# Three PSUM banks for the score maxima and the small jobs of two attention layers, handed out by a table fixed at build time

## The diff under test

Banks 4, 5 and 7 become one pool. While the program is built, every maxima matmul and every job is given, in TensorE's program order, the bank whose booking runs out first; a maximum books its bank for 3 allocations after itself and a job for 5. Before writing, TensorE waits until the bank's previous user has been read: the reduction, if that was a maximum, or the taking of the job. A job still waits for the job before it as well. Nothing else moves; the readers take the same bank from the table.

```diff
+BANKS = (4, 5, 7)
...
         self.order = {}
+        self.bank, self.before = {}, {}
+        free, held = dict.fromkeys(BANKS, 0), {}
+
+        def take(use, lasts):
+
+            b = min(BANKS, key=free.get)
+            self.bank[use], self.before[use] = b, held.get(b)
+            held[b] = use
+            free[b] = len(self.bank) + lasts
+
         for g in self.span:
+            if self.step(g, A_MAX) is not None:
+                for f in range(2):
+                    take(("max", 2 * self.step(g, A_MAX) + f), 3)
             for job in self.jobs(g):
                 self.order[job] = len(self.order)
+                take(job, 5)
...
-        maxs = [ps[:, 4, :], ps[:, 5, :]]
-        misc = ps[:, 7, :]
-        misc_bf = misc.bitcast(BF16)
...
+            def bank_of(use):
+
+                last = layer.before[use]
+                if last and last[0] == "max":
+                    pe.wait_ge(z["mx_taken"], last[1] + 1)
+                elif last:
+                    pe.wait_ge(z["job_taken"], layer.order[last] + 1)
+                return ps[:, layer.bank[use], :]
+
             def job(name, u):
                 no = layer.order[(name, u)]
                 if no:
                     pe.wait_ge(z["job_taken"], no)
+                misc = bank_of((name, u))
+                misc_bf = misc.bitcast(BF16)
...
-                if m:
-                    pe.wait_ge(z["mx_taken"], 2 * m + f - 1)
                 rows = stack[HALF * f:HALF * f + MROW, slot, s // QT]
-                nc.tensor.matmul(maxs[f], rows[:, NK + t * P:NK + (t + 1) * P], rows[:, 0:NK],
+                nc.tensor.matmul(bank_of(("max", 2 * m + f)), rows[:, NK + t * P:NK + (t + 1) * P], rows[:, 0:NK],
                                  start=True, stop=True).then_inc(z["mx_ready"], 1)
...
-                nc.vector.tensor_reduce(row_max[:, c % 2, t, 4 * f + h:4 * f + h + 1], maxs[f], axis=AX.X,
+                nc.vector.tensor_reduce(row_max[:, c % 2, t, 4 * f + h:4 * f + h + 1],
+                                        ps[:, layer.bank[("max", 2 * m + f)], :], axis=AX.X,
                                         op=ALU.max, negate=True).then_inc(z["mx_taken"], 1)
```

More of the change, by code:

```diff
@@ L753, in project @@
                                        (slice(NK, KQ), rest_q, bias_q, 2))
-                src = misc[:, 0:cols.stop - cols.start]
+                src = ps[:, layer.bank[(name, u)], 0:cols.stop - cols.start]
                 act.wait_ge(z["job_ready"], no + 1)
@@ L771, in take @@
                 act.wait_ge(z["job_ready"], layer.order[(name, u)] + 1)
+                misc = ps[:, layer.bank[(name, u)], :]
+                misc_bf = misc.bitcast(BF16)
                 if name == "ct":
@@ L850, in chain_op @@
                 if i == 0:
+                    misc = ps[:, layer.bank[("rs", u)], :]
                     V.tensor_copy(G, misc[:, 0:QT * E].rearrange("p (t e) -> p t e", e=E)).then_inc(z["job_taken"], 1)
@@ L853, in chain_op @@
                 if i == CHAIN_A:
+                    misc = ps[:, layer.bank[("rc", u)], :]
                     V.tensor_copy(t_count[:].rearrange("p k t e -> p (k t e)"), misc[:, 0:2 * QT * E]
@@ L916, in take_outputs @@
                 second = layer.diff and u % 2 == 1
-                got = misc.rearrange("p (m c) -> p m c", c=16)
+                got = ps[:, layer.bank[("ot", u)], :].rearrange("p (m c) -> p m c", c=16)
                 den = got[:, :, HD:HD + 1].rearrange("p (t m) c -> p t (m c)", t=QT)
@@ L947, in add_residual @@
                 rows = x_all[:, QT * b:QT * b + QT, :]
-                nc.vector.tensor_tensor(rows, misc[:, 0:NQ].rearrange("p (t c) -> p t c", t=QT), rows, ALU.add
+                nc.vector.tensor_tensor(rows, ps[:, layer.bank[("proj", u)], 0:NQ].rearrange("p (t c) -> p t c", t=QT), rows, ALU.add
                                         ).then_inc(z["job_taken"], 1)
```

## The computation

```python
# layer 0: two softmax maps per batch, one subtracted from the other
attn1 = softmax(einsum('bhqd,bhkd->bhqk', q1, k1) * SCALE)
attn2 = softmax(einsum('bhqd,bhkd->bhqk', q2, k2) * SCALE)
out = einsum('bhqk,bhkd->bhqd', attn1 - lambda_full * attn2, v1)   # then RMS norm, projection
x = x + out
x = x + ffn0(layernorm(x))        # 8 experts, top 2
# layer 1: ordinary cross attention with biases, then again 8 experts, top 2
x = x + xattn1(layernorm(x), ctx_1024, ctx_1024)
x = x + ffn1(layernorm(x))
```

## Baseline

| what | value |
|---|---|
| time, median of 3 | 1130.48 us (1128.99 to 1134.33) |
| the profiled execution | 1133.24 us, span 1131.4 us |
| TensorE matmul busy | 963.6 us (85%) |
| VectorE busy | 764.2 us (68%) |
| ScalarE busy | 614.9 us (54%) |
| from 200 to 300 us (layer 0 attention) | TensorE 92.77, VectorE 84.11, ScalarE 72.33 us; granted clock 1.00 |
| from 760 to 850 us (layer 1 attention) | TensorE 84.84, VectorE 78.08, ScalarE 66.42 us of 90; granted clock 1.00 |

### One profiled run, no edit

One profiled execution on the slowest core, in us unless ns is written; L12 is line 12 of the kernel. 1 busy time (PEld: TensorE's weight loads), 2 busy tenths in 40 slices (PEclk: granted clock), 3 DMA queues, 4 the chain that ended last, 5 costly groups with the idle time before them and its releaser, 6 DMA issues.

```text
span 1131.4 us, 22742 instructions
## 1 busy us (share of the span) xinstructions
PE 963.6 (85%) x7545; PEld 442.2 (39%) x7545; DVE 764.2 (68%) x2058; ACT 614.9 (54%) x897; POOL 413.6 (37%) x674
## 2 busy tenths in 40 slices
PE   4899999999999999874999947899999994499992
PEld 2133333333333333352666622233333332266662
DVE  4878788888888888435444438778899965444444
ACT  2167777777777777761333321377777672233331
POOL 5234444444434341331222224224455435122221
PEclk9999999999999999986999975599999996699997
DMA  4155452222222212110111133112444200111114
GB/s 125 47 153 155 111 142 61 86 60 83 64 81 62 82 53 63 54 48 24 44 38 39 41 105 94 41 53 67 102 114 103 81 12 29 27 40 41 41 37 123
DMA packets 82468, 79.98 MB, mean 71 GB/s; under 512 B 10604, under 2 KB 74324, under 8 KB 82356
## 3 DMA queue, kind: packets, MB, share of 16 engines
q1 hardware_dynamic: 70948, 45.38, 15.3%
q0 software_dynamic: 11408, 33.15, 9.7%
HBM read 28.09 MB, written 21.60 MB: 44 GB/s over the span
## 4 chain that ended last, share of the span: by engine, by line
PE 57%; DVE 26%; issue 7%; ACT 3%; SPq 2%; DMA 2%; POOLq 2%; POOL 1%; ACTq 0%; DVEq 0%
DVE row_max L911 18%; PE ps L1379 13%; PE ps L699 10%; PE ps L713 10%; PE ps L687 6%; PE ps L1401 4%; PE ps L1390 3%; PE ps L626 2%; POOLq L1557 2%; ACT s_act L1344 2%; DVE x_all L545 1%; PE ps L635 1%; PE ps L632 1%; DVE xn L974 1%; SPq L1286 1%
## 5 line engine op out<-in xcount | busy, mean ns | idle before, releaser
L911 DVE TENSOR_REDUCE row_max<-ps 128x1 f32<-128x512 f32 x768 | 494.9, 682 | 113.0 <-PE ps L699 110.0
L805 ACT ACTIVATE probs<-ps 128x1024 f32<-128x1024 f32 x384 | 390.5, 1024 | 129.1 <-PE ps L687 123.9
L699 PE MATMUL ps<-stack 62*128 62x512 bf16 x768 | 239.3, 407 | 48.4 <-DVE row_max L911 41.6
L713 PE MATMUL ps<-probs,vpad 128*32 128x256 f32 x3072 | 251.7, 397 | 1.1 <-ACT outT L799 0.9
L1379 PE MATMUL ps<-w_exp,s_rowsT 128*128 x312 | 155.8, 623 | 6.4 <-ACT s_act L1344 4.0
L687 PE MATMUL ps<-stack 64*128 64x256 bf16 x1536 | 154.2, 279 | 2.8 <-DMA stack<-max_rows 2.8
L1315 POOL DMA_INDIRECT results<-s_out,s_place x78 | 74.7, 957 | 220.7 <-DVE s_dest L1537 169.0
L1338 ACT COPY s_hidT<-ps 128x512 f32<-128x512 f32 x78 | 45.6, 585 | 161.8 <-PE ps L1390 161.8
L699 PEld LDWEIGHTS ps<-stack 62*128 62x128 bf16 x768 | 63.2, 95 | 161.3 <-DVE row_max L911 126.2
L1525 DVE COPY s_out<-ps 128x128 f32<-128x128 f32 x78 | 22.7, 291 | 138.3 <-PE ps L1401 138.3
L687 PEld LDWEIGHTS ps<-stack 64*128 64x128 bf16 x1536 | 44.7, 95 | 163.9 <-issue 101.0
(11 more groups left out here) (199 smaller groups left out, 985.6 us busy)
## 6 DMA issues: line engine op xcount, KB each, us to landing
stack<-parts SPq DMA_DIRECT2D x96, 128.0 KB, 3.4
rows_in<-zero_rows POOLq DMA_DIRECT2D x21, 520.0 KB, 4.4
w_exp<-in_L_ffn_w_dram POOLq DMA_DIRECT2D x40, 256.0 KB, 3.5
stack<-parts SPq DMA_DIRECT2D x48, 192.0 KB, 3.9
stack<-parts SPq DMA_DIRECT2D x96, 64.0 KB, 3.7
s_rows<-rows_in SPq DMA_DIRECT2D x78, 65.0 KB, 1.8
ctx_sb<-in_ctx_dram SPq DMA_DIRECT2D x16, 256.0 KB, 2.8
w_exp<-results SPq DMA_DIRECT2D x32, 128.0 KB, 3.0
```

The source lines that it names most:

```text
L699: nc.tensor.matmul(maxs[f], rows[:, NK + t * P:NK + (t + 1) * P], rows[:, 0:NK], start=True, stop=True).then_inc(z["mx_ready"], 1)
L713: ins = nc.tensor.matmul(oacc[32 * i:32 * i + 32, col, :], vpad[:, col, pp, kt, i, :], probs[:, p % 4, i, :], start=(s == 0), stop=(s % 8 ...
L805: nc.scalar.activation(probs[:, g % 4], score[g % 2], ACT.Exp, scale=SCALE).then_inc(z["exp_done"], 1)
L911: nc.vector.tensor_reduce(row_max[:, c % 2, t, 4 * f + h:4 * f + h + 1], maxs[f], axis=AX.X, op=ALU.max, negate=True).then_inc(z["mx_taken ...
```

## Timing with the edit

Slower: a run takes 4.8% more time than it did.

The changed kernel takes 1186.65 us (median of 5 runs, 1179.09 to 1190.57) against 1130.28 us: a ratio of 1.0479 (95% interval 1.0454 to 1.0504), 56.4 us slower. The profiled execution was the fastest of the five, 1179.09 us with a span of 1177.3 us, so the trace can show 45.9 us of the 56.4.

What follows compares the result with a forecast made beforehand. The prediction took the critical chain in both attention layers to alternate between TensorE's queue and VectorE's reductions. Its terms, 45 + 26 - 6 = +65 us, gave a forecast of 1195 us, range 1160 to 1225.

Steps and rivals of the forecast that it cites:

- The main cause: In both layers, jobs in consecutive steps after the first get their own step's first maximum's bank and wait for its reduction.
- The size of one wait: Added delay of a waiting job: about 0.56 us in layer 1, 0.4 us in layer 0.
- The start: With the wait, a job starts 1.12 us after its step's first maximum, instead of 0.32 us today.
- The slack: In layer 0, slack for the reductions that follow partly offsets the 64 waits, leaving 0.4 us each.
- The number of waits: Ten waits per unit in layer 1's eight units; eight per two units in layer 0, 64 there.
- The relief: In both layers, maxima rotate over three banks only in stretches of three or more jobless steps: about 6 us saved.
- The sum: Layer 1 waits 45 us plus layer 0 waits 26 us, less 6 us relief: +65 us.
- The way to the other side: New waits end no later than old ones, maxima regain most idle time: about 1115 us; faster by over 0.5%: 0.07.

Runs made afterwards that it cites:

- run 16: Not a follow-up run or kernel: in "Maxima run 16 steps ahead of the scores", run is a verb and 16 counts steps; no time belongs to it.

## Afterwards

### Why the prediction was right

**The main cause, as forecast.** The prediction said that jobs in consecutive steps get the bank of the first maximum of their own step and must wait for its reduction. This is the cause of the slowdown: added alone to the kernel before, with its fixed banks, the 90 waits make it 65.5 us slower (ratio 1.0594, 95% interval 1.0569 to 1.0618); a table that keeps the three shared banks and has none of them, with a job booked for 3 allocations in place of 5, takes 1101.03 us, against 1128.78 us before and 1186.65 us for the change. TensorE works in order, so while the job waits, the value matmuls and the next scores behind it wait as well, and VectorE then runs out of work: 0.87 us of idle time before the job, 1.79 us before the next reduction.

**The size of one wait: somewhat too small.** The prediction had the job start 1.12 us after the maximum, at a cost of 0.56 us in layer 1 and, less an assumed slack for the reductions that follow, 0.4 us in layer 0. In the trace the job starts 1.25 us after it, and the steps with a wait grow by 0.78 us in layer 1 (77.6 to 109.7 us over 41 steps) and 0.69 us in layer 0 (94.9 to 128.2 us over 48); about 3.8 us of layer 1's growth come from four steps in which TensorE's clock was mostly at half (last section), and without this layer 1's wait costs 0.69 us as well. The start was close: one reduction takes 0.69 us, not 0.65, and the hop from its end to the job, put at 0.05 us, is 0.14 us (0.055 us where the wait alone was added to fixed banks). The slack was not there: with the waits added to fixed banks, steps without a job shorten by only 5.1 us of 252.9.

**The number of waits: much too large.** The prediction multiplied a steady unit by the number of units and got 80 in layer 1 and 64 in layer 0, 144 in all. There are 42 and 48. Maxima run 16 steps ahead of the scores; routing jobs trail them, and the last units' loads and projections come early, so the pipeline has all its jobs only in the middle. In layer 1, which has eight units, the four pairs of units have 2, 11, 20 and 9 waits: ten per unit hold in two units alone. In layer 0 eight per pair of units hold in five pairs of eight. At the prediction's own prices the 54 waits too many are 28 us, the largest wrong term of the sum.

**The relief: much too small.** The prediction gave the third bank 6 us, since by its count only stretches of three or more steps without a job could use it. Steps without a job lose 24.1 us in the changed kernel. The 64 of them in stretches of three or more give 7.1 us of this, about what was forecast; 14.4 us come from the 34 that stand in pairs, which the prediction left out, and 2.6 us from the 81 single ones. In layer 0, for instance, the second jobless step after two jobs has its second maximum in the bank of the last job instead of the one that the second maximum of the step before has just filled, and lasts 1.12 us instead of 1.86. With none of the waits, a plain rotation of the three banks (a job booked for 3 allocations) is 27.8 us faster than fixed banks.

**The sum.** 45 + 26 - 6 = +65 us was forecast; 89 measured steps with a wait at 0.735 us each, less 24.1 us, plus 2.6 us in other job steps make +43.9 us in the profiled executions, and the medians differ by 56.4 us. Too many waits, each too cheap, and too little relief partly cancelled: the mechanism was right, but that the number came so close is partly luck. The profiled execution was the fastest of five, and what the other four lost beyond it is not in any trace.

**The way to the other side** was that the new waits end no later than old ones. They end later: no job waited for a reduction before, and with the waits added to fixed banks jobs stand idle 0.78 us each in a run of consecutive jobs.

### What to carry to other kernels

Before sharing buffers by a table, list for each user in the waiting engine's own order who had the buffer last and how long ago. A pool pays where that previous user has mostly been read by then; booking a slow user for longer than a full turn of the pool (5 allocations over 3 banks) pushed the next slow user onto the buffer filled last, and shortening the booking to the pool's own size (3) turned 5% slower into 2.4% faster. Jobs in this rotation wait for reductions a little, which none did with fixed banks (7.3 us in the whole execution), but the maxima wait 31.8 us less. Count such waits over the whole run, with its filling and draining, not per steady unit.

The Trainium skill, "Perfetto Trace Analysis", section "Matmuls", says that independent matmul groups should rotate through PSUM banks so that reading one out overlaps the next group's matmuls. By that rule the plain rotation is the form to choose, and the runs agree (1101.03 us, ratio 0.9761), with a bound to it: the same three banks in another order of use gave 1186.65 us.

### What the runs showed of the hardware that was not expected

TensorE's granted clock fell in the middle of layer 1 in the changed kernel, in a stretch of jobs that wait. Busy time of the engines in three windows (PE, PEld, DVE, ACT, POOL, then the granted clock, the DMA share and GB/s):

```profile
822.00:832.00 10.00, 6.67 (x66) 2.59 (x66) 6.75 (x16) 5.92 (x9) 3.70 (x5) 1.00 0.10 29
832.00:842.00 10.00, 8.10 (x50) 2.93 (x50) 4.32 (x13) 3.58 (x7) 2.60 (x6) 0.51 0.44 105
842.00:852.00 10.00, 8.58 (x88) 3.48 (x90) 8.02 (x25) 6.93 (x11) 4.94 (x9) 0.98 0.18 53
```

In the ten microseconds before, TensorE had been busy for 6.67 us at 2.4 GHz; then it ran at half of that for ten, and the value matmuls took 1.08 us instead of 0.64. The four steps from 830.95 us on took 13.6 us. In the kernel with fixed banks and the same waits they took 9.9 us: there the clock stayed full after a stretch in which TensorE was busy just as little. But it fell there two units later, in the same series of jobs:

```profile
833.00:843.00 10.00, 6.76 (x66) 2.57 (x66) 6.91 (x16) 6.10 (x9) 3.44 (x5) 1.00 0.10 29
913.60:927.20 13.60, 11.26 (x68) 3.75 (x72) 5.86 (x18) 5.80 (x9) 7.21 (x11) 0.50 0.40 98
```

In the plain rotation (a job booked for 3 allocations), which has none of these waits, the clock stayed full from 703.7 us to the last maxima of layer 1 at 886.9 us; in the kernel before, full from 731.0 us, it fell in layer 1 once, for 3.4 us at 751.5 us, and with a job booked for 4 allocations, which leaves 10 such waits in layer 1, once for 3.4 us at 885.1 us. So the two kernels with long runs of waits have the longer stretches at half clock, and waiting may cost more than the wait; that the waits bring them about is not shown. It is a small part of the whole: the traces have the clock at half for 162.8 us in the changed kernel and 156.8 us before. Over its five runs the mean granted clock was 0.932 in the fastest and 0.899 in the slowest (1179.09 and 1190.57 us). Whether such stretches explain this spread is open, since only one of the five was profiled.

An idle time that the trace puts down to "issue" was a wait, too. Where the waits were added to fixed banks, all 90 of them stand in the trace as waits of jobs for reductions and add up to 67 us on the matmul side; in the changed kernel the waits with that name are 40 us, and about as much (38 us) stands at jobs under "issue". In the changed kernel a wait instruction of its own (826.45 to 826.50 us) stands between a reduction's end at 826.42 us and its job at 826.56 us, a hop of 0.14 us; with the wait added to fixed banks the hop is 0.055 us.
